# Attention heads at rows 0 and 64 of TensorE, with a new order of each pass, in a two-layer decoder

## Chip, cores, metric

One core of a Trainium2 chip. The metric is the device time of one execution in microseconds. Three runs of the kernel before gave 833.73 us as median (833.41 to 837.83).

## What is computed

The reference is a decoder of two layers over x, 8 sequences of 256 tokens with 128 features. Cut to what matters here, where ln is a layer norm without gain:

```python
x = x + attention(ln(x), ln(x), 16 heads of 8, one shared k and v)      # layer 0, attn
x = x + attention(ln(x), ctx_1024, 16 heads of 8, with biases)          # layer 0, xattn
x = x + sum of the best 2 of 8 experts                                  # layer 0, ffn
x = x + attention and dynamic convolution across sequences              # layer 1, attn
x = x + attention(ln(x), ctx_1024, 16 heads of 8, relative term)        # layer 1, xattn
x = x + the best of 8 gated experts                                     # layer 1, ffn

def attention(q_in, kv_in):                 # per sequence, per head
    scores = q @ k.T / sqrt(8)              # 256 x 256
    return softmax(scores) @ v              # then all heads @ Wo
```

## The kernel before, in words

`build_decoder` runs the phases one after another: `attention_phase` "self_cross" for both attentions of layer 0, the experts, `across_phase`, `attention_phase` "relative" for the second attention of layer 1, the experts again. The change lies in the two attention phases, with what they share.

An item v of an attention phase is one sequence of one attention: the first phase has n = 16, the second 8. Its q and k (128 features by 256 tokens, float32) are cut into three bf16 parts each (`cut`, L436). The spill (L420) writes them to DRAM six times over, so that `load` (L383) can bring them back as `stackQ` and `stackK`: 48 rows of products of parts for each head, 16 heads side by side. Six further rows, from row 48 (`ROW_REL`), hold the relative term or zeros; then zeros follow up to row 96. A bf16 matmul over 96 rows (L725) so gives the scores in nearly float32. It is made twice. The first goes to `maxP` and serves only for the maximum of each query, which VectorE reduces (L631). The maxima are turned (`negm`, L736), negated and cut into two bf16 halves (L636, L638), and SP writes them as rows 96 and 97 of `stackQ` (L433), against rows of ones in `stackK`. The second matmul, over 98 rows (L747), gives the scores less their maxima, transposed, in `scoresP`. ScalarE takes the exponent (L560), and `pv` (L762) multiplies four heads at a time with v, 32 columns of the array for each head. The sum of the exponents comes out of a column of ones in `Vp`. `ot`, `fin`, `read_fin`, `ont`, `out` and `read_out` turn the result, divide, turn back, multiply with Wo and add to `x_all`. `stat`, `root`, `norm`, `xnt`, `qk` and `v` prepare a later item: statistics on VectorE, the root by Newton on GpSimd (L77 to L82), normed rows on VectorE (L610), their turn, and the projections on TensorE.

The order of the work is written out by hand. `attention_steps` makes one list for all engines, and each engine walks it and issues its own kinds. The list is made of passes t (16 steps h each). Step h holds the maxima of head h of item t and the scores of the head that is `SCORES_LAG` = 6 steps behind that of the item before. `TICK` puts every other kind at a step: (7, "qk", 2, 0) is the q and k projection of item t + 2 after step 7 of pass t. `FIRST_TICK` serves pass 0, `DRAIN` the start of the experts' router, and "warm" steps are matmuls on the identity into `scoresP` that only keep TensorE at work.

Every engine works its list in order. TensorE's maxima wait for VectorE two heads back (two banks of `maxP`), its scores for ScalarE three heads back (three banks of `scoresP`). On SP a pass issues in this order: two DMAs with the rows of the maxima, three or four loads, six of the spill in three pairs (each pair waits for its part of the cut), and the weights of an expert. On GpSimd it is the cut (L443 to L446), for the item's bias of the output L501, the root, and pieces of the expert weights (`weights`, L465).

`front` holds the router's normed rows, which lie in two of the `stackQ`. Therefore `across_phase` clears those again (L1997) before it writes the relative rows.

## Time and profile before

| what | value |
|---|---|
| median of three runs | 833.73 us (833.41 to 837.83) |
| profiled execution | 833.86 us |
| its span from first to last instruction | 832.1 us |
| TensorE busy | 694.1 us, 83% of the span |
| VectorE busy | 565.7 us, 68% |
| ScalarE busy | 407.0 us, 49% |
| GpSimd busy | 419.6 us, 50% |
| mean granted clock of TensorE | 0.910 |

The span covers all phases. The first attention phase takes about the first 297 us, the second lies between 574 and 737 us. The rows below give times in microseconds from the start of the span. PE is TensorE, DVE VectorE, ACT ScalarE, POOL GpSimd, SPq the issue of DMAs by SyncE. Durations of matmuls are modelled and overlap, so prices are best taken from the distance of starts. The timeline merges neighbours of one kind: "x2" is two of them, and the second number runs from the start of the first to the end of the last.

### The profile page before, as it was taken

How to read it: one execution, taken by the hardware profiler on the slowest of the kernel's cores; microseconds unless marked ns; L12 is line 12 of the kernel's file. 1: busy time of each engine (PE TensorE's matmuls, PEld its weight loads, DVE VectorE, ACT ScalarE, POOL GpSimd, SP SyncE). 2: the span in 40 equal slices, each digit the busy share in tenths (PEclk: the TensorE clock that was granted, in tenths of full speed). 3: DMA queues.
4: the chain of work that ended last, by engine and by line, in shares of the span. 5: the costliest groups of instructions: out<-in, count | busy, mean ns of one | idle time of the engine just before them, and what ended most of it. 6: DMA issues, size and time to landing. Idle time of an engine off the chain costs nothing. (4 is left out here: it accounts for less than half of the span.)

```text
span 832.1 us, 16407 instructions
## 1 busy us (share of the span) xinstructions
PE 694.1 (83%) x5640; PEld 491.6 (59%) x5640; DVE 565.7 (68%) x1257; ACT 407.0 (49%) x848; POOL 419.6 (50%) x522
## 2 busy tenths in 40 slices
PE   7799999999999986999950766677799999887961
PEld 6456666566665575788840436666556655476751
DVE  5477887788788737445436879994577878735653
ACT  5347767667776711555521441101147766635530
POOL 6332534554551235777744439933444551434774
PEclk9679999999999987999985897879979999978996
DMA  6433434544752020111123100001566633010114
GB/s 175 125 91 82 123 86 97 136 110 94 149 119 41 2 53 12 54 53 52 53 81 83 18 2 0 1 1 52 129 162 136 151 98 59 3 52 20 51 55 123
DMA packets 73149, 62.07 MB, mean 75 GB/s; under 512 B 10058, under 2 KB 65034, under 8 KB 72906
## 3 DMA queue, kind: packets, MB, share of 16 engines
q1 hardware_dynamic: 69102, 52.90, 25.9%
q0 software_dynamic: 3968, 8.13, 3.3%
q8 instruction: 48, 0.79, 0.4%
q14 instruction: 31, 0.25, 0.1%
HBM read 34.39 MB, written 26.18 MB: 73 GB/s over the span
## 5 line engine op out<-in xcount | busy, mean ns | idle before, releaser
L631 DVE TENSOR_REDUCE self_cross_mx<-self_cross_maxP 128x2 f32<-128x512 f32 x256 | 163.1, 681 | 57.4 <-PE self_cross_maxP L725 56.4
L560 ACT ACTIVATE self_cross_prob<-self_cross_scoresP 128x512 f32<-128x512 f32 x256 | 139.7, 603 | 41.0 <-PE self_cross_scoresP L747 40.0
L725 PE MATMUL self_cross_maxP<-stackK,stackQ 96*128 96x256 bf16 x512 | 103.8, 287 | 3.5 <-DVE self_cross_mx L631 1.8
L631 DVE TENSOR_REDUCE relative_mx<-relative_maxP 128x2 f32<-128x512 f32 x128 | 82.0, 683 | 34.4 <-PE relative_maxP L725 34.0
L747 PE MATMUL self_cross_scoresP<-stackQ,stackK 98*128 98x256 bf16 x512 | 98.2, 276 | 3.0 <-DMA stackQ<-self_cross_mparts 2.8
L560 ACT ACTIVATE relative_prob<-relative_scoresP 128x512 f32<-128x512 f32 x128 | 69.8, 599 | 27.4 <-PE relative_scoresP L747 26.8
L443 POOL TENSOR_TENSOR self_cross_parts<-self_cross_qk,self_cross_parts 128x512 bf16<-128x512 f32 x15 | 17.3, 1156 | 119.1 <-ACT self_cross_parts L530 58.7
L1310 POOL DMA_INDIRECT result_rows<-ffn_y,ffn_put x62 | 61.0, 985 | 21.9 <-issue 15.5
L1305 POOL DMA_INDIRECT stackQ<-token_rows,ffn_take x62 | 60.1, 969 | 23.5 <-issue 17.7
L762 PE MATMUL self_cross_outP<-self_cross_prob,Vp 128*32 128x256 f32 x1024 | 69.4, 389 | 1.2 <-ACT self_cross_prob L560 1.2
L1536 DVE TENSOR_TENSOR ffn_hlo<-ffn_hTP,ffn_hhi 128x512 fp32r<-128x512 f32 (+1 forms) x62 | 36.5, 590 | 46.7 <-ACT ffn_hhi L1393 46.7
L747 PEld LDWEIGHTS self_cross_scoresP<-stackQ,stackK 98*128 98x128 bf16 x512 | 44.6, 99 | 36.0 <-issue 13.8
L725 PEld LDWEIGHTS self_cross_maxP<-stackK,stackQ 96*128 96x128 bf16 x512 | 42.8, 101 | 35.3 <-DVE self_cross_mx L631 29.0
L1674 PE MATMUL ffn_yP<-experts_down,ffn_hhi 128*128 x202 | 55.0, 343 | 0.7 <-DVE ffn_hlo L1536 0.6
L725 PE MATMUL relative_maxP<-stackK,stackQ 96*128 96x256 bf16 x256 | 50.9, 283 | 4.6 <-DVE relative_mx L631 2.7
L747 PE MATMUL relative_scoresP<-stackQ,stackK 98*128 98x256 bf16 x256 | 48.9, 278 | 3.4 <-DMA stackQ<-relative_mparts 3.2
L1675 PE MATMUL ffn_yP<-experts_down,ffn_hlo 128*128 x202 | 44.9, 222 | 0.0
L762 PEld LDWEIGHTS self_cross_outP<-self_cross_prob,Vp 128*32 128x32 f32 x1024 | 26.9, 110 | 26.9 <-issue 7.6
L1674 PEld LDWEIGHTS ffn_yP<-experts_down,ffn_hhi 128*128 128x128 f32 x202 | 38.0, 188 | 1.4 <-issue 1.4
L1675 PEld LDWEIGHTS ffn_yP<-experts_down,ffn_hlo 128*128 128x128 f32 x202 | 38.6, 191 | 0.0
L1920 POOL TENSOR_TENSOR across_cproduct<-across_vS,across_taps 128x1024 f32<-128x1024 f32 x16 | 33.9, 2131 | 5.3 <-PE across_convP L2264 5.3
L762 PE MATMUL relative_outP<-relative_prob,Vp 128*32 128x256 f32 x512 | 35.1, 393 | 1.0 <-ACT relative_prob L560 1.0
(354 smaller groups left out, 1581.6 us busy)
## 6 DMA issues: line engine op xcount, KB each, us to landing
stackQ<-part_scratch SPq DMA_DIRECT2D x48, 192.0 KB, 3.4
...
```

The costliest lines, as they stand in the source:

```text
L443: eng.tensor_tensor(parts[:, 1, :, :], qk32[:, :, :], parts[:, 0, :, :], ALU.subtract).then_inc(s_part, 1)
L560: act.activation(prob[q % 2][:, m % QUAD, :, :].rearrange("p b c -> p (b c)"), scoresP[m % SBANKS][:, :, :].rearrange("p b c -> p (b c)"), ...
L631: dve.tensor_reduce(mx[v % 2][:, :, k:k + 1], maxP[m % 2][:, :, :], AX.X, ALU.max).then_inc(s_max, 1)
L725: ins = pe.matmul(maxP[m % 2][:, c, :], stackQ[v % STACKS][0:ROWS_MAX, k, c * P:(c + 1) * P], stackK[v % STACKS][0:ROWS_MAX, head_of(v, k) ...
L747: ins = pe.matmul(scoresP[m % SBANKS][:, c, :], stackK[v % STACKS][:, head_of(v, turn_of(k)), c * P:(c + 1) * P], stackQ[v % STACKS][0:ROW ...
L762: ins = pe.matmul(outP[32 * g:32 * g + 32, k // 2, :], Vp[v % VBUFS][:, c, at:at + VW], prob[k % 2][:, g, c, :], start=(not second and c = ...
L1305: pool.indirect_dma_start(xg[i % GATHERS], None, xtab, bass.IndirectOffsetOnAxis(ap=take[:, i:i + 1], axis=0)).then_inc(s_gather[i % GATHE ...
L1310: pool.indirect_dma_start(ytab, bass.IndirectOffsetOnAxis(ap=put[:, i:i + 1], axis=0), y[i % YBUFS][:, :], None)\
L1536: dve.tensor_tensor(hlo[i % 2][:, :], hTP[i % 2][:, 0:n_down * P], hhi[i % 2][:, :].bitcast(F32), ALU.subtract)\
L1674: pe.matmul(dst[:, 0:2 * P], hhi[i % 2][:, cols], both, start=(k == 0), stop=False, skip_group_check=True)
L1675: ins = pe.matmul(dst[:, 0:P], hlo[i % 2][:, cols], hi, start=False, stop=(gated and k == n_down - 1), skip_group_check=True)
L1920: pool.tensor_tensor(cproduct[m % 2][:, :, :].rearrange("p s (h d) -> p s h d", d=HD), vS[:, :, half, :].rearrange("p s (h d) -> p s h d", ...
```

## The change

It does these things in the attention phases:

- The 16 heads lie in two halves of the rows: heads 0 to 7 from row 0, heads 8 to 15 from row 64, eight side by side. The 54 rows of the maxima and the 56 of the scores contain no filling of zeros. There are four buffers of each stack instead of three.
- Consecutive heads of the maxima and of the scores lie in different halves (`max_head_at`, `head_at`), and with `SCORES_LAG` = 7 the two of one step do so too. TensorE issues their four matmuls in turn: maxima, scores, maxima, scores ("heads").
- `maxP` has three banks and `scoresP` two.
- VectorE splits the maxima before they are turned ("split", after step 15). The turn is a bf16 matmul with 32 columns of weights, ScalarE copies it out.
- Every kind has a new step. `norm` comes a pass ahead, `ont`, `out` and their reads go to the pass after, and one pass more is walked. The root is a kind of its own place.
- In pass 0 three warm matmuls follow each of the first seven steps, and the two warm stretches before it are shorter (44 and 24 for 58 and 40). Wo and the bias of v are loaded in passes 1 to 3 by four DMAs each, in a new order of their rows, and the output's bias is worked out in pass 5.
- The router's rows have memory of their own. The clearing in `across_phase` goes, and the relative rows are written by 16 DMAs instead of 6.

```diff
-ROWS_MAX = 96
-ROW_M = 96
-ROWS_ALL = 98
+ROWS_MAX = ROWS_QK + 6
+ROW_M = ROWS_MAX
+ROWS_ALL = ROW_M + 2
+HALF = 64
+HH = H // 2
...
 VW = 2 * SLOT
 VCOLS = SLOT + H * VW
...
-STACKS = 3
+STACKS = 4
...
-SBANKS = 3
+SBANKS = 2
+MBANKS = 3
...
-SCORES_LAG = 6
+SCORES_LAG = 7
...
 TICK = (
-    (0, "negm", -1, 0),
-    (0, "read_negm", -1, 0),
-    (1, "norm", 2, 0),
-    (2, "pv", -2, 2),
+    (0, "pv", -2, 1),
+    (1, "negm", -1, 0),
+    (1, "read_negm", -1, 0),
+    (2, "ont", -3, 0),
+    (2, "read_ont", -3, 0),
+    (2, "weights", 0, 0),
     (3, "xnt", 2, 0),
     (3, "load", 1, 0),
-    (5, "read_xnt", 2, 0),
-    (7, "qk", 2, 0),
-    (7, "read_qk", 2, 0),
-    (8, "weights", 0, 0),
-    (12, "weights", 0, 1),
-    (13, "weights_in", 1, 0),
-    (7, "ot", -2, 0),
-    (7, "pv", -2, 3),
-    (9, "v", 2, 0),
-    (10, "fin", -2, 0),
-    (10, "read_fin", -2, 0),
-    (10, "stat", 3, 0),
-    (12, "read_v", 2, 0),
-    (12, "pv", -1, 0),
-    (12, "read_ont", -2, 0),
-    (13, "ont", -2, 0),
-    (15, "out", -2, 0),
-    (15, "pv", -1, 1),
-    (15, "read_out", -2, 0),
+    (3, "root", 3, 0),
+    (4, "read_xnt", 2, 0),
+    (4, "out", -3, 0),
+    (5, "read_out", -3, 0),
+    (6, "pv", -2, 2),
+    (8, "pv", -2, 3),
+    (8, "norm", 3, 0),
+    (9, "weights", 0, 1),
+    (10, "qk", 2, 0),
+    (10, "ot", -2, 0),
+    (12, "read_qk", 2, 0),
+    (12, "fin", -2, 0),
+    (13, "read_fin", -2, 0),
+    (13, "pv", -1, 0),
+    (14, "v", 2, 0),
+    (14, "read_v", 2, 0),
+    (14, "weights_in", 1, 0),
+    (15, "split", 0, 0),
+    (15, "stat", 4, 0),
 )
...
-WARM_THIRD = 58
-WARM_LOADS = 40
+WARM_THIRD = 44
+WARM_LOADS = 24
+WARM_MAXIMA = 3
...
 FIRST_TICK = (
-    (0, "norm"),
-    (0, "xnt"),
-    (0, "read_xnt"),
-    (1, "qk"),
-    (1, "read_qk"),
-    (2, "v"),
-    (2, "read_v"),
-    (2, "clear"),
+    (0, "norm", 1),
+    (0, "xnt", 1),
+    (0, "read_xnt", 1),
+    (1, "qk", 1),
+    (1, "read_qk", 1),
+    (1, "norm", 2),
+    (2, "v", 1),
+    (2, "read_v", 1),
+    (2, "clear", 1),
 )
...
-    (0, 1, ("fstat", range(0, 6))),
-    (0, 1, ("froot", range(0, 1))),
-    (0, 11, ("fnorm", range(0, 6))),
-    (1, 0, ("fstat", range(6, 7))),
-    (1, 0, ("froot", range(1, 2))),
+    (0, 6, ("fstat", range(0, 6))),
+    (0, 6, ("froot", range(0, 1))),
+    (0, 12, ("fnorm", range(0, 6))),
     (1, 0, ("fscale", range(0, 6))),
...
-    (1, 5, ("fturn", range(4, 6))),
-    (1, 5, ("fcopy", range(4, 6))),
+    (1, 6, ("fstat", range(6, 7))),
+    (1, 6, ("froot", range(1, 2))),
+    (1, 7, ("fturn", range(4, 6))),
+    (1, 7, ("fcopy", range(4, 6))),
...
+BO_AT = 5
+LATE_WEIGHTS = (
+    (1, 9, "wo", 0),
+    (2, 9, "wo", 1),
+    (3, 9, "bv", 0),
+    (BO_AT, 5, "bvw", 0),
+    (BO_AT, 7, "bo", 0),
+)
+
+
+def head_at(k):
+
+    return HH * (k % 2) + QUAD * (k // HH) + 2 * (k % QUAD // 2) + k // QUAD % 2
+
+
+def group_at(k):
...
+def max_head_at(k):
+
+    return HH * (k % 2) + k // 2
+
+
+def rows_of(head, count):
+
+    return slice(HALF * (head // HH), HALF * (head // HH) + count)
...
-    for t in range(n + 2):
+    for t in range(n + 3):
         for h in range(H):
             m = H * (t - 1) + h - SCORES_LAG
             add("scores", m // H, m % H)
             add("max", t, h)
+            out.append(("heads", t, h))
+            if t == 0 and h < SCORES_LAG:
+                add("warm", 2, WARM_MAXIMA)
...
+            for dt, at, kind, v in LATE_WEIGHTS:
+                if t == dt and at == h:
+                    out.append((kind, v, 0))
...
-        mparts = sb("mparts", [H, 2, S], BF16)
+        mcut = sb("mcut", [P, HALVES, 2, H], BF16)
+        mparts = sb("mparts", [2 * H, S], BF16)
+        ident16 = sb("ident16", [P, P], BF16)
...
-            rows = stackK[i][ROW_M:ROWS_ALL, :, :].rearrange("p h q -> p (h q)").bitcast(F32)
-            eng.memset(rows, ONES_BF16).then_inc(done, 1)
+            eng.memset(stackK[i][:, :, :].rearrange("p h q -> p (h q)").bitcast(F32), ONES_BF16).then_inc(done, 1)
...
+            def by_place(i, k):
+
+                for at, src in ((0, 0), (1, 2), (2, 1), (3, 3)):
+                    sp.dma_start(W[i][k][32 * at:32 * at + 32, :], layers[i][k][32 * src:32 * src + 32, :]).then_inc(s_wo[i], 16)
...
                 for half in range(2):
-                    lo = half * H // 2
-                    sp.dma_start(stackQ[v % STACKS][0:ROWS_QK, lo:lo + H // 2, :],
-                                 scratch[v % 2, 0].rearrange("s (d h) q -> (s d) h q", h=H)[:, lo:lo + H // 2, :])\
+                    lo = half * HH
+                    at = half * HALF
+                    sp.dma_start(stackQ[v % STACKS][at:at + ROWS_QK, :, :],
+                                 scratch[v % 2, 0].rearrange("s (d h) q -> (s d) h q", h=H)[:, lo:lo + HH, :])\
                         .then_inc(s_load[half], 16)
...
+                    nk = 1 if layer(v)["mqa"] else HH
+                    sp.dma_start(stackK[v % STACKS][at:at + ROWS_QK, 0:nk, :],
+                                 scratch[v % 2, 1].rearrange("s (d h) q -> (s d) h q", h=H)[:, lo:lo + nk, :])\
+                        .then_inc(s_load[half], 16)
...
                 elif kind == "read_negm":
-                    sp.wait_ge(s_mlo, v + 1)
+                    sp.wait_ge(s_mparts, v + 1)
                     for c in range(2):
-                        sp.dma_start(stackQ[v % STACKS][ROW_M + c:ROW_M + c + 1, :, :], mparts[:, c, :])\
+                        sp.dma_start(stackQ[v % STACKS][ROW_M + c:HALF + ROW_M + c + 1:HALF, :, :], mparts[H * c:H * c + H, :])\
                             .then_inc(s_mrows, 16)
...
+                        fill_ones(pool, s_kones, 0, 0)
                         for i in range(2):
                             fill_v(pool, s_vones, i, i)
                     if v == 1 and first_load:
-                        for i in range(2):
-                            fill_ones(pool, s_kones, i, i)
+                        fill_ones(pool, s_kones, 1, 1)
...
+                elif kind == "read_negm":
+                    act.wait_ge(s_negm_mm, v + 1)
+                    if v >= 1:
+                        act.wait_ge(s_mrows, 32 * v)
+                    act.activation(mparts[:, :], miscA[0:2 * H, 0:S], ACT.Copy).then_inc(s_mparts, 1)
...
                     dve.wait_ge(s_max_mm, m + 1)
-                    if k == 0 and v >= 2:
-                        dve.wait_ge(s_negm_mm, v - 1)
-                    dve.tensor_reduce(mx[v % 2][:, :, k:k + 1], maxP[m % 2][:, :, :], AX.X, ALU.max).then_inc(s_max, 1)
-                elif kind == "read_negm":
-                    dve.wait_ge(s_negm_mm, v + 1)
+                    at = max_head_at(k)
+                    dve.tensor_reduce(mx[v % 2][:, :, at:at + 1], maxP[m % MBANKS][:, :, :], AX.X, ALU.max).then_inc(s_max, 1)
+                elif kind == "split":
+                    dve.wait_ge(s_max, H * (v + 1))
                     if v >= 1:
-                        dve.wait_ge(s_mrows, 32 * v)
-                    dve.tensor_scalar(mparts[:, 0, :], miscA[0:H, 0:S], -1.0, None, ALU.mult).then_inc(s_mhi, 1)
+                        dve.wait_ge(s_negm_mm, v)
+                    dve.tensor_scalar(mcut[:, :, 0, :], mx[v % 2][:, :, :], -1.0, None, ALU.mult).then_inc(s_mhi, 1)
                     dve.wait_ge(s_mhi, v + 1)
-                    dve.scalar_tensor_tensor(out=mparts[:, 1, :], in0=miscA[0:H, 0:S], scalar=-1.0,
-                                             in1=mparts[:, 0, :], op0=ALU.mult, op1=ALU.subtract).then_inc(s_mlo, 1)
+                    dve.scalar_tensor_tensor(out=mcut[:, :, 1, :], in0=mx[v % 2][:, :, :], scalar=-1.0,
+                                             in1=mcut[:, :, 0, :], op0=ALU.mult, op1=ALU.subtract).then_inc(s_mlo, 1)
...
+            def max_half(m, c):
+                v, k = divmod(m, H)
+                h = max_head_at(k)
+                rows = rows_of(h, ROWS_MAX)
+                return pe.matmul(maxP[m % MBANKS][:, c, :], stackQ[v % STACKS][rows, h % HH, c * P:(c + 1) * P],
+                                 stackK[v % STACKS][rows, keys_of(v, h), :], start=True, stop=True)
+
+            def scores_half(m, c):
+                v, k = divmod(m, H)
+                h = head_at(k)
+                rows = rows_of(h, ROWS_ALL)
+                return pe.matmul(scoresP[m % SBANKS][:, c, :], stackK[v % STACKS][rows, keys_of(v, h), c * P:(c + 1) * P],
+                                 stackQ[v % STACKS][rows, h % HH, :], start=True, stop=True)
+
...
+                elif kind == "heads":
+                    ahead = H * v + k if v < n else None
+                    behind = H * (v - 1) + k - SCORES_LAG
+                    if not 0 <= behind < H * n:
+                        behind = None
+                    if ahead is not None:
+                        if k < 2:
+                            pe.wait_ge(s_load[k], loaded(v))
+                        if ahead >= MBANKS:
+                            pe.wait_ge(s_max, ahead - MBANKS + 1)
+                        max_half(ahead, 0)
+                    if behind is not None:
+                        if behind % H == 0:
+                            if ahead is not None:
+                                max_half(ahead, 1).then_inc(s_max_mm, 1)
+                            pe.wait_ge(s_mrows, 32 * (behind // H + 1))
+                        if behind >= SBANKS:
+                            pe.wait_ge(s_exp, behind - SBANKS + 1)
+                        scores_half(behind, 0)
+                    if ahead is not None and (behind is None or behind % H):
+                        max_half(ahead, 1).then_inc(s_max_mm, 1)
+                    if behind is not None:
+                        scores_half(behind, 1).then_inc(s_scores, 1)
...
-                    pe.wait_ge(s_max, H * (v + 1))
+                    pe.wait_ge(s_mlo, v + 1)
+                    pe.wait_ge(s_ident16, 1)
...
-                        pe.wait_ge(s_onT, v - 1)
+                        pe.wait_ge(s_on, v - 1)
...
-                        ins = pe.transpose(miscA[0:H, c * P:(c + 1) * P], mx[v % 2][:, c, :], ident[:, :])
+                        ins = pe.matmul(miscA[0:2 * H, c * P:(c + 1) * P], mcut[:, c, :, :].rearrange("p a h -> p (a h)"),
+                                        ident16[:, :], start=True, stop=True)
                     ins.then_inc(s_negm_mm, 1)
-                elif kind == "scores":
...
                         for g in range(QUAD):
-                            at = VW * head_of(v, turn_of(QUAD * k + g)) + (0 if second else SLOT)
+                            at = VW * values_of(v, HH * (g // 2) + QUAD * (k // 2) + 2 * (g % 2) + k % 2) + (0 if second else SLOT)
...
                     pe.wait_ge(s_on, v + 1)
+                    pe.wait_ge(s_v, min(v + 5, n))
+                    if v >= 1:
+                        pe.wait_ge(s_x, v)
                     for c in range(HALVES):
-                        ins = pe.transpose(miscA[:, c * P:(c + 1) * P], on[:, c, :], ident[:, :])
+                        ins = pe.transpose(miscB[:, c * P:(c + 1) * P], on[:, c, :], ident[:, :])
...
-        yield ([sb(f"stackQ{i}", [P, H, S], BF16) for i in range(STACKS)],
-               [sb(f"stackK{i}", [ROWS_ALL, H, S], BF16) for i in range(STACKS)],
+        yield ([sb(f"stackQ{i}", [P, HH, S], BF16) for i in range(STACKS)],
```

## Rows read from the trace of the kernel before

**Rows 1.** The page, busy us, share, instructions of each engine

```profile
PE 694.1 (83%) x5640; PEld 491.6 (59%) x5640; DVE 565.7 (68%) x1257; ACT 407.0 (49%) x848; POOL 419.6 (50%) x522
```

**Rows 2.** Window of one pass: busy us of each engine, granted clock, DMA

```profile
core 0: us, PE busy (x) PEld busy (x) DVE busy (x) ACT busy (x) POOL busy (x), PEclk, DMA share, GB/s
...
217.30:232.80 15.50, 15.38 (x153) 9.62 (x151) 12.78 (x27) 11.39 (x25) 8.06 (x12) 1.00 0.52 107
```

**Rows 3.** Source view of L736: duration ns, first and last start us

```profile
L736 PE MATMUL self_cross_miscA<-ident,self_cross_mx x32: 270/272/421, 44.0 to 275.7; 128*16 128x128 f32 x32
...
L736 PE MATMUL relative_miscA<-ident,relative_mx x16: 270/272/421, 604.3 to 710.7; 128*16 128x128 f32 x16
```

**Rows 4.** Timeline of TensorE, 217.2 to 262 us

```profile
217.27 0.38 PE L736 MATMUL self_cross_miscA<-ident,self_cross_mx 128*16 128x128 f32 x2
217.49 0.38 PE L747 MATMUL self_cross_scoresP<-stackQ,stackK 98*128 98x256 bf16 x2
217.71 0.38 PE L725 MATMUL self_cross_maxP<-stackK,stackQ 96*128 96x256 bf16 x2
...
222.72 0.60 PE L706 MATMUL self_cross_miscB<-self_cross_xnT,self_cross_wq 128*128 128x256 f32 x2
223.15 0.59 PE L707 MATMUL self_cross_miscB<-ctxT_sb,self_cross_wk 128*128 128x256 f32 x2
223.67 1.07 PE L762 MATMUL self_cross_outP<-self_cross_prob,Vp 128*32 128x256 f32 x16
224.68 0.39 PE L747 MATMUL self_cross_scoresP<-stackQ,stackK 98*128 98x256 bf16 x2
...
261.89 0.38 PE L736 MATMUL self_cross_miscA<-ident,self_cross_mx 128*16 128x128 f32 x2
```

**Rows 5.** Timeline of VectorE, 217.2 to 233 us

```profile
218.08 0.40 DVE L636 TENSOR_SCALAR self_cross_mparts<-self_cross_miscA 16x256 bf16<-16x256 f32 x1
...
218.86 0.67 DVE L631 TENSOR_REDUCE self_cross_mx<-self_cross_maxP 128x2 f32<-128x512 f32 x1
219.45 0.58 DVE L610 TENSOR_SCALAR self_cross_xn<-x_all,self_cross_mv,self_cross_rstd 128x128 f32<-128x128 f32 x2
219.97 3.66 DVE L631 TENSOR_REDUCE self_cross_mx<-self_cross_maxP 128x2 f32<-128x512 f32 x6
...
227.26 0.35 DVE L645 RECIPROCAL self_cross_rec<-self_cross_miscA 128x32 f32<-128x32 f32 x1
...
228.66 3.09 DVE L631 TENSOR_REDUCE self_cross_mx<-self_cross_maxP 128x2 f32<-128x512 f32 x5
231.67 0.41 DVE L656 TENSOR_TENSOR x_all<-self_cross_miscB,x_all 128x256 f32<-128x256 f32 x1
```

**Rows 6.** Timeline of ScalarE, 217.2 to 233 us

```profile
223.78 0.47 ACT L529 ACTIVATE self_cross_qk<-self_cross_miscB,self_cross_bq 128x256 f32<-128x256 f32 x1 [0.59 <-PE self_cross_miscB L707]
```

**Rows 7.** Timeline of GpSimd, 217.2 to 233 us

```profile
225.43 1.16 POOL L443 TENSOR_TENSOR self_cross_parts<-self_cross_qk,self_cross_parts 128x512 bf16<-128x512 f32 x1 [6.81 <-ACT self_cross_parts L530]
...
227.78 1.16 POOL L446 TENSOR_TENSOR self_cross_parts<-self_cross_r,self_cross_parts 128x512 bf16<-128x512 f32 x1
...
232.87 1.27 POOL L910 TENSOR_TENSOR experts_up_lo<-self_cross_raw,experts_up_hi 128x512 fp32r<-128x512 f32 x1
```

**Rows 8.** Timeline of the SP queue, 222 to 237 us

```profile
225.44 4.39 SPq L420 DMA_DIRECT2D part_scratch<-self_cross_parts  x6
234.48 1.15 SPq L433 DMA_DIRECT2D stackQ<-self_cross_mparts  x2
```

**Rows 9.** Source view of L433, the rows of the maxima

```profile
DMA to landing us min/median/max: 1.8/1.8/3.9
```

**Rows 10.** Window in the first pass, columns as in rows 2

```profile
30.00:40.00 10.00, 8.59 (x32) 5.10 (x32) 4.72 (x8) 5.31 (x7) 5.04 (x5) 0.50 0.52 140
```

**Rows 11.** Timeline of all engines, 22.5 to 27 us

```profile
23.17 0.38 PE L725 MATMUL self_cross_maxP<-stackK,stackQ 96*128 96x256 bf16 x2
...
26.57 0.69 DVE L631 TENSOR_REDUCE self_cross_mx<-self_cross_maxP 128x2 f32<-128x512 f32 x1 [0.84 <-PE self_cross_maxP L725]
```

167 lines of the change are left out of this document (68 added, 99 removed).

## The prediction

> **What bounds the kernel now.** I read the busy shares first. TensorE leads with 694.1 us, VectorE has 565.7, ScalarE and GpSimd about half the span [rows 1]. A share over the whole span mixes stages, so I then cut one pass out of the first attention phase. In it TensorE is busy 15.38 of 15.50 us at full clock, VectorE 12.8, ScalarE 11.4, GpSimd 8.1 [rows 2]. The reader is to see that VectorE has nearly 3 us of room in a pass and TensorE has none. A pass is told by its one turn of maxima (L736): 44.0 to 275.6 us is 15 intervals in the first phase, 15.4 us each, and 604.3 to 710.7 is 7 in the second, 15.2 us each [rows 3].
>
> TensorE's pass adds up from starts, since reported durations (0.38 us) overlap. A head costs 0.22 us for two matmuls of the maxima and 0.22 for two of the scores, so 16 heads cost 7.0 us. The q and k projection takes 0.86. One pv (16 matmuls) takes 1.01 us to the next start, and 0.09 more before it (0.52 from L707 to it, where two such matmuls need 0.43): four pv cost 4.4. The small blocks go at 0.11 a matmul, as the turn of maxima does (0.22 for two): xnt 2, v 4, fin 4, ont 2, out 4, negm 2, so 18 matmuls, 2.0 us [rows 4]. Sum 14.3 of 15.5: the remaining 1.2 us are waits, most for VectorE, whose reductions follow each other at 0.60 us.
>
> VectorE's own pass: sixteen reductions at 0.60 are 9.6 us; normed rows 0.52; the halves of the maxima 0.78 (218.08 to 218.86); reciprocal, on and statistics 1.40 (227.26 to 228.66); residual 0.4. Sum 12.7 [rows 5].
>
> **The change, part by part.**
>
> *Heads in two 64-row halves.* Maxima and scores contract over 54 and 56 rows that lie at row 0 or row 64. At each step the head of the maxima lies in one half and that of the scores in the other (7 steps of lag are odd), and their matmuls are issued in turn, to different banks. If the two run side by side, a step costs two times 0.11, not four. No matmul of the trace lies in one half of the rows. The nearest row is pv, where four matmuls with 32 columns each share the array: sixteen of 256 columns end in 1.01 us, which one after another at 0.215 (L706 and L707, two in 0.43) would be 3.4 [rows 4]. That is 3.4 times as fast, so I take full pairing: 7.0 becomes 3.5 us, gain 3.5. The bounds are 0 (no pairing) and 3.5.
>
> *Changes of the array's shape.* Entering pv costs 0.09 us and leaving it about 0.15 (1.01 less four times 0.215), 0.24 together, while the turn of maxima, which stays in full rows, costs nothing extra (0.22 for its two) [rows 4]. Now the heads themselves have another shape than the seven small blocks (negm, ont, xnt, out, qk, fin, v), which were free. At pv's price minus a little overlap, 0.2 each, that is 1.5 us a pass; the ends are 0 (the row of negm) and 1.7. The Trainium skill (TensorEngine Tiling (Array Packing), Key Properties) speaks against the change here: it says that a switch of tiling mode drains TensorE. By that rule all seven pay and TensorE needs the 12.3 us below; by the row of negm none does, TensorE needs 10.8, and VectorE bounds alone.
>
> TensorE after: 14.3 - 3.5 + 1.5 = 12.3 us.
>
> *Turn of maxima.* VectorE now splits the maxima before they are turned, on 128x32 values, and the turn's result is copied by ScalarE. VectorE loses 0.78 us and gains two small operations. Their price is not in the trace; bounds are 0.2 (two of the aggregates, 0.10 apart in the 1.40 us stretch) and 0.8 (as now), I take 0.4. VectorE after: 12.3 us. ScalarE gains one copy, 0.3 to 0.4 us, to under 12: covered by its 4 us of room; without that cover each pass would be longer by it.
>
> *Three banks for maxima, two for scores.* The maxima may run three reductions (1.8 us) ahead, which covers a pv and a small block. The scores lose a bank, but ScalarE is free about 3 us of each pass [rows 2], and a scores matmul waits only for the exp two heads back. I cost this at nothing; if that cover is gone, TensorE stands still while ScalarE copies q and k (1.65 us from 223.78 to GpSimd's start at 225.43 [rows 6, 7]), less the one head that is ahead: up to 1 us a pass.
>
> *Places.* The q and k projection moves from step 7 to 10 and its copy to 12, pv to 0, 6, 8 and 13, ont and out into the next pass, so that the phase has one pass more in its drain, with only these in it: they ran at the end of the pass before, and the chain fin, on, ont, out is as long. Zero. The SP queue gets one DMA more per pass with shared keys, four per late weight in passes 1 to 3, and the relative rows come in 16 issues instead of 6. At about 0.45 us of issue each they fit, as SP issues some 7 us per pass of 15.5 (4.4 for the spills, 1.2 for the maxima, the loads 0.4 each) [rows 8].
>
> Both engines stand at 12.3 us. They run coupled through three banks, and TensorE now waits for the split before negm. I keep about the waits of now, 1.0 us: **a pass of 13.3 us**, 2.1 less than 15.4. Regular passes are 13 intervals in the first phase and 5 in the second: 18 x 2.1 = 38 us. The last two of each phase (13.7 us by 261.89 to 275.6 [rows 3, 4]) have no projection, norm or statistics: VectorE needs 11.1 and I take 11.8, 4 x 1.9 = 8 us.
>
> *First passes.* From 30 to 40 us the clock granted is 0.50, the 1.2 GHz level, after TensorE had waited for load and bias chains; the bias of out and its wait sit before the second maximum (first maximum on TensorE at 23.17, second reduction only at 26.57) [rows 10, 11]. The change moves that to pass 5 and puts three fillers after each of the first seven heads. The first phase's pass 0 lasts 20.8 us (23.2 to 44.0), its later ones 15.4; I take 4 us of the difference of 5.4, and 1 us for the 30 fillers fewer ahead of the second phase's first maximum, which wait for the same loads; 0 and 8 together are the ends.
>
> Sum: 38 + 8 + 5 = 51. The profiled execution took 833.86 us (span 832.1), the median of three is 833.73, so the sum stands against the median as well: **about 783 us**.
>
> **The rivals.**
>
> *A chain through GpSimd and SP becomes the bound.* From ScalarE's first copy of q and k (223.78) to the end of the last spill's issue (225.44 + 4.39) are 6.05 us [rows 6, 8]. Behind it on SP stand the rows of the maxima, two issues of 1.15 us together and 1.8 to land [rows 8, 9]: to the landing of the second some 8.4 us. Before, the copy was at step 7 and the same stretch had 15 steps. Now it begins after step 12 and the scores need those rows at step 23: 10.5 steps of 0.83 are 8.7 us. GpSimd's own turn (the cut 3.5 from 225.43, then bias, a weight piece and root until 232.87 [rows 7]) must end before norm at step 24: 9.1 us after the copy's start against about 9.5. Both just fit. If one misses, by landings like the 3.9 us seen [rows 9], a pass becomes 14.3: 18 x 1.0 = 18 us less gain, 801 us. For it: the margins of 0.2 to 0.5 us. Against: steps 12 to 23 hold three pv and are longer than the mean.
>
> *Slower: the halves don't pair, the changes of shape cost.* Then TensorE has 14.3 + 1.5 = 15.8 plus 0.8 of waits, 16.6: 18 x 1.2 + 4 x 0.6 = 24 us more, less about 2 of the first passes: 856 us. It decides where a pair of matmuls takes over 0.17 us (3.5 us saved over 32 pairs are 0.11 each; 1.5 us of shape changes eat 0.05). For it: two weight loads of 128 columns must now fit into 0.11 us. Against: pv's four.
>
> *The change doesn't do what it says.* The pairing holds only where nothing waits, and half of it is lost to order: pass 15.3, 18 x 0.1 and the last and first passes give 1 to 3 us: 831 us. For it: a trace of before has no such pair. Against: order holds both matmuls of a pair free of waits but for one semaphore each.
>
> **How the numbers follow.** Forecast 0.62, chain 0.20, no pairing 0.12, nothing 0.06. The lower end is a VectorE-bound pass of 12.4 us: 18 x 0.9 = 16 below 783, 767. The upper takes in the chain at 801 and one that costs 0.8 us more a pass, 815. No pairing lies outside. A measurement of this kernel can tell 0.5% from no change: faster 0.83, same 0.05, slower 0.12.
>
> **What would show it.** Starts of a maxima and a scores matmul some 10 ns apart, next pair 0.11 later. About 0.1 us more before and after each small block. Turns of maxima 13.3 us apart, VectorE busy over 90% of a pass. No full SP wait before the scores at step 7; if TensorE waits there for the rows of the maxima, the chain is the bound. Clock 1.00 from about 25 us on. Wrong would be: starts 0.11 apart one by one; a pass over 14 us with GpSimd or SP named; the clock at 1.2 GHz in regular passes.

## The result, and the profile after

The kernel after the change takes 821.1 us (median of four runs, 816.4 to 825.6) against 834.1 of the kernel before on the same chip: a ratio of 0.984, 95% interval 0.980 to 0.988. That is 13 us faster. The forecast was 783 us, 767 to 815: the sign held, the size did not, and the measured time lies above the range. The profiled execution took 825.6 us; its span of 823.9 us is 8.2 us shorter than that of the profiled one of before.

First the page of the kernel after: busy time, then two of its costliest groups (busy, mean ns of one, idle time before them and what ended it).

```profile
PE 661.7 (80%) x5609; PEld 423.0 (51%) x5622; DVE 573.3 (70%) x1258; ACT 402.6 (49%) x870; POOL 419.0 (51%) x522
...
L716 PE MATMUL self_cross_maxP<-stackK,stackQ 54*128 54x256 bf16 x512 | 96.3, 291 | 10.1 <-DVE self_cross_mx L683 8.4
...
L723 PE MATMUL self_cross_scoresP<-stackQ,stackK 56*128 56x256 bf16 x512 | 92.0, 289 | 12.7 <-DMA stackQ<-self_cross_mparts 9.5
```

TensorE is busy 32 us less than in [rows 1], and the kernel is 8 us shorter: the rest has become idle time. The two groups name what ended it: the rows of the maxima, a DMA into stackQ, and VectorE's reductions.

The turn of maxima (now L816) marks the passes, as in [rows 3].

```profile
L816 PE MATMUL self_cross_miscA<-self_cross_ident,self_cross_mcut x32: 219/229/314, 39.7 to 263.3; 128*32 128x128 bf16 x32
...
L816 PE MATMUL relative_miscA<-relative_ident,relative_mcut x16: 219/229/314, 600.7 to 696.7; 128*32 128x128 bf16 x16
```

The 15 intervals of the first phase mean 14.9 us (15.4 before), the seven of the second 13.7. The mean hides two kinds. These are the starts' differences, in order, worked out from each trace; those of e1 and e2, experiments below, stand beside them:

```
after, first phase:   16.2 12.5 12.6 16.0 13.3 16.7 13.3 18.3 13.3 18.6 13.3 16.9 13.0 17.1 12.4
e1 (weights early):   16.2 12.4 12.5 12.6 13.3 13.3 13.3 13.3 13.3 13.3 13.3 13.3 13.0 13.2 12.4
e2 (weights late):    16.2 12.5 12.6 12.6 13.3 21.3 13.3 20.5 13.3 20.9 13.3 20.6 12.9 13.2 12.4
after, second phase:  14.9 13.3 13.3 14.7 14.2 13.3 12.4
e1, second phase:     13.0 13.1 12.6 12.6 12.6 12.4 12.4
```

From the fourth interval on every second pass of the kernel after is 13.0 to 13.3 us, the forecast's size, and every other one 16.0 to 18.6. The long ones follow the load of an expert's weights, which comes once in two passes in the first phase (512 KB) and in every pass of the second (384 KB). Here is such a place: SP's queue (start, length of the issues), then TensorE, GpSimd and VectorE.

```profile
204.93 0.81 SPq L464 DMA_DIRECT2D part_scratch<-self_cross_parts  x2
205.78 0.43 SPq L477 DMA_DIRECT2D self_cross_raw<-experts  x1
206.25 1.07 SPq L481 DMA_DIRECT2D stackQ<-self_cross_mparts  x2
```
```profile
208.40 0.39 PE L716 MATMUL self_cross_maxP<-stackK,stackQ 54*128 54x256 bf16 x2
210.51 0.40 PE L723 MATMUL self_cross_scoresP<-stackQ,stackK 56*128 56x256 bf16 x4 [1.72 <-DMA stackQ<-self_cross_mparts]
```
```profile
209.90 1.04 POOL L977 TENSOR_TENSOR experts_up_hi<-self_cross_raw,self_cross_one 128x512 fp32r<-128x512 f32 x1 [4.31 <-DMA self_cross_raw<-experts]
...
212.91 0.19 POOL L85 TENSOR_TENSOR self_cross_rstd<-self_cross_rstd,self_cross_nt 128x2 f32<-128x2 f32 x1
213.18 1.27 POOL L980 TENSOR_TENSOR experts_up_lo<-self_cross_raw,experts_up_hi 128x512 fp32r<-128x512 f32 x1
```
```profile
213.14 1.65 DVE L662 TENSOR_SCALAR self_cross_xn<-x_all,self_cross_mv,self_cross_rstd 128x128 f32<-128x128 f32 x2 [1.29 <-POOL self_cross_rstd L85]
```

The kernel before had the same order in SP's queue, with gaps in it:

```profile
214.31 0.43 SPq L429 DMA_DIRECT2D self_cross_raw<-experts  x1
218.95 1.15 SPq L433 DMA_DIRECT2D stackQ<-self_cross_mparts  x2
```

The reader is to see two chains from one cause. The spills of q and k now end late, since their copy moved from step 7 to 12; the 512 KB of weights are issued at 205.78 right behind the last of them, and 0.5 us ahead of the two small transfers of the maxima's rows, where before they had 4.6 us. TensorE, which was ready at 208.8, stands still for those rows until 210.51, 4.3 us after SP took up the first of them; by the issues here and the 1.8 us of [rows 9] 2.9 would do. And GpSimd, whose first weight piece stands ahead of its root, waits 4.31 us for the weights, so that root and normed rows are late, and the two operations of L662 take 1.65 us beside GpSimd's L980 (0.58 for the same two in [rows 5]).

The third cost is the clock. The windows are, in order: up to that wait, behind it, then the drains of the two phases, from the last turn of maxima to the first matmul of the router, in the kernel after and in the kernel before (columns: busy time by engine, granted clock, DMA share, GB/s).

```profile
203.80:210.00 6.20, 4.71 (x52) 2.22 (x48) 5.82 (x14) 4.14 (x9) 1.89 (x3) 1.00 0.65 175
210.00:216.00 6.00, 5.49 (x44) 2.68 (x45) 3.56 (x6) 3.02 (x6) 3.87 (x8) 0.72 0.47 104
...
263.30:293.00 29.70, 25.19 (x215) 13.31 (x215) 12.77 (x54) 14.33 (x28) 5.11 (x13) 0.89 0.00 1
696.70:730.40 33.70, 26.56 (x216) 13.86 (x215) 16.26 (x67) 14.64 (x30) 11.09 (x30) 0.80 0.01 2
```
```profile
275.60:299.30 23.70, 20.59 (x210) 12.89 (x208) 13.06 (x55) 13.27 (x26) 5.11 (x13) 1.00 0.01 2
710.50:738.60 28.10, 22.35 (x211) 13.72 (x209) 16.51 (x67) 13.65 (x28) 11.02 (x30) 0.94 0.01 1
```

After TensorE had stood for 1.72 us a part of the stretch was granted at the 1.2 GHz level (0.72 in the mean). And the drains take 29.7 and 33.7 us, where before they took 23.7 and 28.1: 11.6 us more, costed at nothing.

### The profile page after: what moved, and what is told of

It reads as the page before. It is cut to its first block and busy times, and to the rows that moved or that the text cites. A ratio compares the mean times of both kernels' runs of the same rounds, so it can differ in the third digit from the quotient of the medians.

```text
span 823.9 us, 16400 instructions
## 1 busy us (share of the span) xinstructions
PE 661.7 (80%) x5609; PEld 423.0 (51%) x5622; DVE 573.3 (70%) x1258; ACT 402.6 (49%) x870; POOL 419.0 (51%) x522
## 5 line engine op out<-in xcount | busy, mean ns | idle before, releaser
L683 DVE TENSOR_REDUCE self_cross_mx<-self_cross_maxP 128x2 f32<-128x512 f32 x256 | 162.9, 685 | 33.9 <-PE self_cross_maxP L716 32.9
L609 ACT ACTIVATE self_cross_prob<-self_cross_scoresP 128x512 f32<-128x512 f32 x256 | 142.9, 597 | 62.0 <-PE self_cross_scoresP L723 59.5
L716 PE MATMUL self_cross_maxP<-stackK,stackQ 54*128 54x256 bf16 x512 | 96.3, 291 | 10.1 <-DVE self_cross_mx L683 8.4
L723 PE MATMUL self_cross_scoresP<-stackQ,stackK 56*128 56x256 bf16 x512 | 92.0, 289 | 12.7 <-DMA stackQ<-self_cross_mparts 9.5
L609 ACT ACTIVATE relative_prob<-relative_scoresP 128x512 f32<-128x512 f32 x128 | 71.5, 597 | 32.3 <-PE relative_scoresP L723 31.6
L830 PE MATMUL self_cross_outP<-self_cross_prob,Vp 128*32 128x256 f32 x1024 | 75.8, 418 | 0.0
L1380 POOL DMA_INDIRECT result_rows<-ffn_y,ffn_put x62 | 61.0, 984 | 21.8 <-issue 14.9
L1375 POOL DMA_INDIRECT ffn_front_xn<-token_rows,ffn_take x62 | 60.1, 969 | 23.5 <-issue 17.7
L716 PEld LDWEIGHTS self_cross_maxP<-stackK,stackQ 54*128 54x128 bf16 x512 | 35.4, 97 | 62.0 <-DVE self_cross_mx L683 36.8
L716 PE MATMUL relative_maxP<-stackK,stackQ 54*128 54x256 bf16 x256 | 48.0, 291 | 4.5 <-DMA stackK<-part_scratch 3.0
L723 PE MATMUL relative_scoresP<-stackQ,stackK 56*128 56x256 bf16 x256 | 45.1, 287 | 6.3 <-ACT relative_prob L609 3.0
L723 PEld LDWEIGHTS self_cross_scoresP<-stackQ,stackK 56*128 56x128 bf16 x512 | 31.8, 97 | 24.6 <-DMA stackQ<-self_cross_mparts 11.2
L830 PEld LDWEIGHTS self_cross_outP<-self_cross_prob,Vp 128*32 128x32 f32 x1024 | 28.2, 115 | 27.9 <-issue 17.2
```

Source lines behind the costliest of these rows:

```text
L609: act.activation(prob[q % 2][:, group_at(k), :, :].rearrange("p b c -> p (b c)"), scoresP[m % SBANKS][:, :, :].rearrange("p b c -> p (b c) ...
L683: dve.tensor_reduce(mx[v % 2][:, :, at:at + 1], maxP[m % MBANKS][:, :, :], AX.X, ALU.max).then_inc(s_max, 1)
L716: return pe.matmul(maxP[m % MBANKS][:, c, :], stackQ[v % STACKS][rows, h % HH, c * P:(c + 1) * P], stackK[v % STACKS][rows, keys_of(v, h), ...
L723: return pe.matmul(scoresP[m % SBANKS][:, c, :], stackK[v % STACKS][rows, keys_of(v, h), c * P:(c + 1) * P], stackQ[v % STACKS][rows, h % ...
L830: ins = pe.matmul(outP[32 * g:32 * g + 32, k // 2, :], Vp[v % VBUFS][:, c, at:at + VW], prob[k % 2][:, g, c, :], start=(not second and c = ...
L1375: pool.indirect_dma_start(xg[i % GATHERS], None, xtab, bass.IndirectOffsetOnAxis(ap=take[:, i:i + 1], axis=0)).then_inc(s_gather[i % GATHE ...
```

## The experiments

All ratios are to the kernel before, run beside the experiment on one chip; the kernel after stands at 0.984.

**e1. The load of the weights at another step.**

```diff
-    (14, "weights_in", 1, 0),
+    (4, "weights_in", 1, 0),
```

> The load of an expert's weights is issued at step 4, behind the load of the stacks, instead of at step 14 behind the last spill; nothing else changes. Theory (weights ahead of the rows of the maxima): the long passes, 16.0 to 18.6 us after each expert load in the first phase (seven) and 14.2 to 14.9 in the second (three), are made by that transfer alone, through TensorE's wait for the rows of the maxima and GpSimd's wait for the weights. All passes come to 13.0 to 13.5 us, 30.6 us less in all: 788 to 795 us against 821. Rival (the chain from the copy of q and k has no slack by itself): the long passes only fall to some 15 us, 805 to 812. Second rival (it was the clock alone): no change of passes, 818 to 824.

The load now stands behind the load of the stacks and the root of step 3. 790.7 us, ratio 0.945 (0.940 to 0.949), inside the theory's 788 to 795. The table above shows every long pass gone. Two windows of whole passes, one of the layer without biases and one with, and one step pair in TensorE's timeline:

```profile
79.70:92.30 12.60, 12.60 (x155) 6.68 (x151) 12.09 (x24) 10.81 (x23) 5.79 (x6) 1.00 0.35 102
132.20:145.50 13.30, 12.81 (x152) 6.57 (x150) 12.65 (x28) 11.58 (x25) 8.13 (x13) 1.00 0.48 121
```
```profile
134.16 0.28 PE L716 MATMUL self_cross_maxP<-stackK,stackQ 54*128 54x256 bf16 x1
134.16 0.28 PE L723 MATMUL self_cross_scoresP<-stackQ,stackK 56*128 56x256 bf16 x1
134.28 0.27 PE L716 MATMUL self_cross_maxP<-stackK,stackQ 54*128 54x256 bf16 x1
134.28 0.27 PE L723 MATMUL self_cross_scoresP<-stackQ,stackK 56*128 56x256 bf16 x1
134.48 0.71 PE L859 MATMUL self_cross_miscB<-self_cross_wo,self_cross_onT 128*128 128x128 f32 x4
135.13 0.28 PE L716 MATMUL self_cross_maxP<-stackK,stackQ 54*128 54x256 bf16 x1
```

In the pass without biases TensorE is busy in 12.60 of 12.60 us: it bounds the pass, without a wait. A maxima and a scores matmul start 3 to 4 ns apart, the next pair 0.12 later, so the halves pair in full. Before the out block (L859) lie 0.20 us instead of 0.11, and behind it 0.21 of its 0.64.

**e2. The load of the weights behind the rows of the maxima.**

```diff
-    (14, "weights_in", 1, 0),
     (1, "read_negm", -1, 0),
+    (1, "weights_in", 0, 0),
...
-                if at == h and (kind not in ("stat", "root") or t + dv >= B):
+                if at == h and (kind not in ("stat", "root") or t + dv >= B) and (kind, t) != ("weights_in", 0):
```

> The load of an expert's weights goes behind the rows of the maxima, at step 1 of the pass that uses it. TensorE's wait for the rows (1.3 to 2.4 us at ten places) must vanish; GpSimd still waits for the weights ahead of its root, so VectorE's normed rows stay late. If the rows' wait carries most of the cost: 16 to 22 us less, 799 to 805. If GpSimd's wait and the late norm carry it: at most 5 us less, 816 to 822, and odd passes stay at 16 us. If the clock falls after any stall, both: 808 to 814.

823.4 us, ratio 0.985 (0.979 to 0.991): no gain over the kernel after. The nearest value is the second, and it was too mild: the odd passes did not stay at 16 us. The table above splits the effect, since GpSimd has a root only from pass 5 on. In the passes without one the interval that was 16.0 became 12.6: the rows of the maxima alone had cost that. In those with a root it became 20.5 to 21.3. One window of a pass with a root, then the longest wait of GpSimd and of TensorE in it:

```profile
105.40:126.70 21.30, 15.31 (x155) 7.42 (x151) 14.44 (x28) 12.47 (x26) 10.07 (x14) 0.84 0.38 100
```
```profile
113.07 1.04 POOL L977 TENSOR_TENSOR experts_up_hi<-self_cross_raw,self_cross_one 128x512 fp32r<-128x512 f32 x1 [6.67 <-DMA self_cross_raw<-experts]
```
```profile
118.60 0.39 PE L716 MATMUL self_cross_maxP<-stackK,stackQ 54*128 54x256 bf16 x1 [5.16 <-DVE self_cross_mx L683]
```

GpSimd waits 6.67 us, VectorE then for the root, with the reductions queued behind its normed rows, and TensorE 5.16 for a free bank of maxima. Both chains are real, and by e1 the load has a slot that hurts neither.

**e3. GpSimd's root ahead of the weight pieces**, the load left where the change has it.

```diff
-    (2, "weights", 0, 0),
     (3, "root", 3, 0),
+    (3, "weights", 0, 0),
```

> GpSimd takes the root ahead of the first two weight pieces; the load of the weights stays ahead of the rows of the maxima. The rows' wait must stay (about 2 us at 85, 115, 145, 176, 208 and 238 us); VectorE's wait for the root and its 1.39 us operation beside GpSimd go. If the rows' wait carries most: 4 to 10 us less, 811 to 817. If GpSimd's wait carries it: 16 to 22 us less, 799 to 805.

815.0 us, ratio 0.971 (0.965 to 0.977), 11 us under the kernel after by the ratios. The first value of the expectation, or just beyond it: the long passes with a root fell to 14.7 to 17.0 us, and the rows' wait stayed (1.06 us up to 146.96, 1.16 up to 175.09, and 2.92 at the longest).

```profile
141.10:155.80 14.70, 13.16 (x153) 6.64 (x151) 13.37 (x28) 11.58 (x25) 8.13 (x13) 1.00 0.59 144
```

From the second to the last turn of maxima of the first phase it took 198.6 us (56.8 to 255.4), where the kernel after took 207.3 and e1 182.5. So of the 24.8 us that the misplaced load costs there, some 9 go with GpSimd's order. Some 16 are left in a kernel in which TensorE waits for the rows of the maxima once in every long pass; that they hang on the rows, as the 3.4 us of the pass without a root do by e2, is an argument, since the run with both changes, the root first and the load behind the rows, was not made. The expectation had named the same order of sizes.

**e4. The order in the drain.**

```diff
-    (0, 12, ("fnorm", range(0, 6))),
+    (0, 13, ("fnorm", range(0, 6))),
```

> In the drain VectorE reads fin of the last pass but one before the normed rows of the next phase's front, not after them (step 13 instead of 12). Theory (order in the drain): TensorE's wait of 2.0 us for on at 276.0 and the fall of the clock behind it (0.66 from 277 to 284 us) go, in both phases: 4 to 8 us less, 813 to 817. Rival (the drain is longer for its additional pass, whatever the order): 0 to 1.5 us less, 819.5 to 821.

820.6 us, ratio 0.980 (0.975 to 0.985): the intervals overlap, so it is not told apart from the kernel after, and the time is the rival's. The wait it aimed at is this one, in the kernel after, on VectorE and on TensorE:

```profile
274.12 3.17 DVE L1066 TENSOR_SCALAR ffn_front_xn<-x_all,ffn_front_mv,ffn_front_rstd 128x128 f32<-128x128 f32 x12 [3.91 <-POOL ffn_front_rstd L85]
277.19 0.35 DVE L697 RECIPROCAL self_cross_rec<-self_cross_miscA 128x32 f32<-128x32 f32 x1
```
```profile
278.06 0.44 PE L851 MATMUL self_cross_miscB<-ident,self_cross_on 128*128 128x128 f32 x2 [1.75 <-DVE self_cross_on L701]
```

Twelve normed rows of the next front wait 3.91 us for GpSimd's root and stand in VectorE's queue ahead of the last pass's reciprocal. With the swap the wait for on left, but the root was as late as ever, and the turn of the front stands ahead of on's. The first drain took 27.7 us instead of 29.7, and the second 33.3 instead of 33.7. That is no proof of a gain, since the same drain takes 26.8 to 29.8 us in the profiles of the kernels that left it unchanged (after, e1, e2, e3, e6, e8, e9).

**e5. Maxima and scores from the same half** (on e1).

```diff
 def max_head_at(k):
...
-    return HH * (k % 2) + k // 2
+    return HH * (1 - k % 2) + k // 2
...
-                            pe.wait_ge(s_load[k], loaded(v))
+                            pe.wait_ge(s_load[1 - k], loaded(v))
```

> On top of e1 the maxima take their heads from the same half of the rows as the scores of the same step (the order of heads of the maxima is shifted by one), everything else as in e1: the price of pairing. Theory (a step's two pairs run one after another): starts 0.11 us apart one by one, TensorE needs 3.5 us more a pass; from passes of 12.5 and 13.3 us to 15.8 to 16.6 us, so 22 passes times 3.0 = 66 us more than e1: 845 to 870 us. Rival (the passes are bound by VectorE or by the chain, and matmuls overlap anyway): under 20 us more, 790 to 810.

850.8 us, ratio 1.021 (1.014 to 1.029): slower than before the change, 64 us behind e1 by the ratios. The price is in the expected 845 to 870, but the passes are not: 14.3 us in the layer with biases, not 15.8 to 16.6. TensorE's timeline shows why. A lone step between small blocks, then two steps in a row:

```profile
173.36 0.28 PE L716 MATMUL self_cross_maxP<-stackK,stackQ 54*128 54x256 bf16 x1
173.48 0.27 PE L723 MATMUL self_cross_scoresP<-stackQ,stackK 56*128 56x256 bf16 x1
173.59 0.27 PE L716 MATMUL self_cross_maxP<-stackK,stackQ 54*128 54x256 bf16 x1
173.70 0.27 PE L723 MATMUL self_cross_scoresP<-stackQ,stackK 56*128 56x256 bf16 x1
...
174.54 0.29 PE L716 MATMUL self_cross_maxP<-stackK,stackQ 54*128 54x256 bf16 x2
174.66 0.29 PE L723 MATMUL self_cross_scoresP<-stackQ,stackK 56*128 56x256 bf16 x2
174.78 0.28 PE L716 MATMUL self_cross_maxP<-stackK,stackQ 54*128 54x256 bf16 x2
```

The lone step runs one by one, 0.11 us apart, as expected. In the two steps in a row eight matmuls start within 0.36 us, because the next step's maxima lie in the other half than this step's scores and run beside them. So the edit undoes the pairing only at the six steps that stand alone between small blocks: 0.54 us instead of 0.32, 1.3 together. The five double steps take 0.56 to 0.66 where e1 has 0.54 to 0.65, 0.3 together. That is nearly all of the 1.7 us from the 12.6 that TensorE needs in e1 to 14.3. Elsewhere passes took 15.5 to 18.6 us: there TensorE waited up to 1.3 us for VectorE's split, and the clock was 0.81 and 0.89 in the windows of two such passes. The split itself had become slower:

```profile
90.76 1.18 DVE L688 TENSOR_SCALAR self_cross_mcut<-self_cross_mx 128x32 bf16<-128x32 f32 x1
91.97 0.97 DVE L690 SCALAR_TENSOR_TENSOR self_cross_mcut<-self_cross_mx,self_cross_mcut 128x32 bf16<-128x32 f32 x1
```

In the regular passes of e1 the two take 0.3 to 0.5 and 0.2 us. In e5 they had moved beside other pieces of GpSimd's work (its L494 and L977). So the lone steps cost some 1.7 us in each of 22 passes, an estimate of 37 of the 64 us. Beside them the traces show this split and the clock behind it, and that the sum fell into the expected range is luck. No kernel here has the pairing undone in all 16 steps.

**e6. Three banks for scores, two for maxima** (on e1).

```diff
-SBANKS = 2
-MBANKS = 3
+SBANKS = 3
+MBANKS = 2
```

> On top of e1: three banks for the scores and two for the maxima, as before the change. Theory (the third bank of the maxima covers a pv and a small block): passes 0.3 to 1.0 us longer each, and the drain of each phase 1 to 3 us shorter, since there only scores run (waits for the exp of 0.4 to 0.9 us at four places of the drain go): 793 to 806 us. Rival (the third bank is worth nothing): passes unchanged, 785 to 789.

810.6 us, ratio 0.974 (0.968 to 0.979): 24 us behind e1 by the ratios, above the 793 to 806 expected. Passes are 13.2 and 14.3 us instead of 12.6 and 13.3. The wait sits behind the turn of maxima:

```profile
127.31 0.28 PE L716 MATMUL self_cross_maxP<-stackK,stackQ 54*128 54x256 bf16 x1 [0.97 <-DVE self_cross_mx L683]
```

The second half of the theory fell: the first drain is as long as in e1 (28.2 us), so the bank that the scores lost is not what lengthened it.

**e7 and e10. The front's statistics in the drain** (on e1; e10 is the same kernel again).

```diff
-    (0, 6, ("fstat", range(0, 6))),
+    (0, 1, ("fstat", range(0, 5))),
+    (0, 6, ("fstat", range(5, 6))),
     (0, 6, ("froot", range(0, 1))),
-    (0, 12, ("fnorm", range(0, 6))),
+    (0, 13, ("fnorm", range(0, 6))),
```

> On top of e1, in the drain: statistics of five of the six units at step 1, the sixth and the root at step 6, the normed rows behind the read of fin (step 13). The root of the front (3.7 us on GpSimd from 244.4 in e1) then starts some 3 us sooner, and neither fin nor on waits. Theory (VectorE's order in the drain): the wait of 2.0 us and the clock of 0.76 behind it go, the stretch from the last turn of maxima to the end of the phase falls from 28.2 to 24 to 26 us: 782 to 787 us. Rival (two banks of scores and the longer chain keep the drain): no more than 1 us less, 789 to 791.

> The kernel of e1 again, beside the next one on one chip, so that the drain's share can be read: 0.940 to 0.949 of the kernel before.

> The kernel of e7 again. In the profiles its two drains took 25.0 and 27.7 us against 28.2 and 33.3 in e1, 8.8 us less together. Theory (all of that reaches the end): 7 to 10 us under e9. Rival (the clock's falls move elsewhere and give some of it back): 3 to 6 us under e9.

e7 took 782.2 us (ratio 0.941, 0.935 to 0.946), in the theory's range but only 3 us under e1 by the ratios; its first drain took 25.0 us. On one chip e9, which is e1 again, took 789.7 (0.947, 0.943 to 0.950) and e10 783.4 (0.940, 0.936 to 0.943): 6.3 us less, in the rival's range of 3 to 6 or just above it. The drains of e9, then of e10:

```profile
237.00:263.80 26.80, 22.24 (x216) 12.34 (x215) 12.71 (x54) 14.35 (x28) 5.13 (x13) 1.00 0.00 1
662.10:695.70 33.60, 26.47 (x215) 13.80 (x215) 16.16 (x66) 14.55 (x30) 11.02 (x30) 0.85 0.01 2
```
```profile
238.20:263.20 25.00, 22.23 (x215) 12.34 (x214) 12.25 (x52) 14.18 (x28) 5.11 (x13) 1.00 0.00 1
659.30:689.20 29.90, 25.00 (x216) 13.39 (x215) 15.63 (x63) 14.41 (x30) 10.96 (x30) 0.89 0.01 2
```

5.5 us less in the drains of these two profiles (the first drain took 25.0 us in e7 and e12 as well, but 27.7 in e11). 25.0 and 29.9 are still 1.3 and 1.8 us more than the 23.7 and 28.1 of before; one block of on and out more per drain and the changes of shape are in the timeline, but no experiment parted them. This kernel (e7 and e10) is the fastest of all, 0.955 of the kernel after by the ratios.

**e8. The weights from ScalarE's queue** (on the kernel after, at its step 14).

```diff
-                elif kind == "weights_in" and v % (n // E) == 0:
+                elif kind == "weights_in" and v == 0:
...
+                elif kind == "weights_in" and v and v % (n // E) == 0:
...
+                    act.dma_start(raw[e % 2][:, :], experts.dram[e, :, 0:experts.cols]).then_inc(s_raw[e % 2], 16)
```

> The kernel after the change, with the loads of the experts' weights issued by ScalarE at step 14 instead of by SP: the same transfer at nearly the same time, not ahead of the rows of the maxima in SP's own queue. Theory (it is the order in SP's queue that delays the rows): rows land 1.8 us after issue, passes 13.3 us, 788 to 800. Rival (the transfer takes the DMA engines, whatever the queue): rows land 3 to 4 us after issue, long passes stay at 15 us or more, 805 to 822.

789.0 us, ratio 0.946 (0.940 to 0.952), the long passes gone (none over 14.2 us behind the first): the theory's time, yet not its mechanism. ScalarE comes to the load at 186.45, while SP's spills have only begun, so the transfer starts 3.8 us ahead of the rows instead of 0.5. From the timeline SP's issues, and from the source view of the spills the time to their landing over the whole run:

```profile
185.74 4.50 SPq L464 DMA_DIRECT2D part_scratch<-self_cross_parts  x6
190.28 1.08 SPq L481 DMA_DIRECT2D stackQ<-self_cross_mparts  x2
```
```profile
DMA to landing us min/median/max: 1.6/2.4/5.4
```

The three spills that SP issued right behind ScalarE's load took 3.9 to 5.4 us to land, the same three in passes without a load 2.1 to 2.4. So the transfer delays what is issued behind it in another queue as well; the spills have the slack for it and the rows of the maxima do not. So the moment counts: e1, early and in SP's own queue, gives nearly the same time. A load from ScalarE's queue at the old moment was not run. The Trainium skill (DMA: Bandwidth & Descriptors, Issuing engines are not separate DMA queues) says that transfers of any issuing engine run on the same 16 DMA engines and interleave; the landing times of e8 agree.

**e11. No fillers in the first maxima** (on e10).

```diff
-WARM_MAXIMA = 3
+WARM_MAXIMA = 0
```

> On top of e10, without the three fillers behind each of the first seven maxima of a phase: what they are worth. Theory of the forecast (they keep the clock up): the first passes lose 2 to 4 us. Rival (the clock is at 1.2 GHz from 26 us on in spite of them, so they only take time): 0 to 2 us less. Second phase the same way.

784.2 us, ratio 0.940 (0.935 to 0.944): no difference from e10, the rival's value. The same stretch of the first pass in e10 and in e11:

```profile
27.00:33.00 6.00, 5.61 (x37) 2.60 (x36) 5.16 (x9) 2.50 (x5) 5.16 (x5) 1.00 0.47 133
33.00:40.00 7.00, 4.58 (x25) 1.86 (x24) 6.93 (x12) 1.49 (x4) 5.67 (x5) 0.71 0.63 176
```
```profile
27.00:33.00 6.00, 5.64 (x22) 2.27 (x22) 4.74 (x9) 2.34 (x4) 4.96 (x5) 0.50 0.53 141
33.00:40.00 7.00, 4.69 (x23) 2.25 (x21) 5.61 (x10) 1.27 (x3) 4.54 (x5) 0.50 0.55 159
```

The fillers do raise the granted clock (1.00 and 0.71 against 0.50), and it buys nothing: the second turn of maxima starts at 53.6 us with them and at 52.9 without (the first at 38.6 and 39.9).

**e12. Two turns side by side** (on e10).

```diff
     (2, "read_ont", -3, 0),
-    (3, "xnt", 2, 0),
+    (2, "xnt", 2, 0),
```

> On top of e10, the turn of the normed rows (xnt) stands right behind the turn of on (ont) at step 2 instead of at step 3: one change of the array's shape fewer in and out. Theory (a change costs 0.09 going in and 0.10 coming out, and TensorE has no idle time in a pass): 0.19 to 0.24 us less a pass, 22 passes: 4 to 5 us under e10. Rival (the pass is bound elsewhere, or xnt now waits for the copy of the turned maxima, 0.3 to 0.5 us): no gain, or up to 5 us more.

787.4 us, ratio 0.943 (0.939 to 0.947): no gain. The passes went from 12.6 to 12.8 us without biases and from 13.3 to 13.2 with.

```profile
135.78 0.44 PE L852 MATMUL self_cross_miscB<-ident,self_cross_on 128*128 128x128 f32 x2
136.37 0.41 PE L751 MATMUL self_cross_miscA<-ident,self_cross_xn 128*128 128x128 f32 x2 [0.15 <-ACT self_cross_mparts L623]
```

The two blocks now follow each other in full rows, but the second waits for ScalarE's copy of the turned maxima, as the rival had it: 0.43 us from the last turn of on to it, where 0.20 would go to a change of shape. What was saved went into that wait.

## Why the forecast missed

**The bound and the sum of TensorE: right, within 0.3 us.** Pairing was forecast at 3.5 us a pass in full, shape changes at 0.2 each for seven blocks, TensorE at 12.3. With nothing in the way it needs 12.56 (e1), all of it busy. A change costs 0.09 going in and 0.10 coming out, which is the 0.2 of the forecast. The Trainium skill (TensorEngine Tiling (Array Packing), Key Properties) says that a change of tiling mode drains TensorE. The in and out of e1 agree, and the block of negm, which in the kernel before stayed free at 0.11 a start, does so no more (0.20 in, 0.15 out).

**Waits of 1.0 us a pass: half right.** Undisturbed passes are 12.5 us in the layer without biases and in the second phase (no waits), and 13.3 with biases (0.35 more behind the turn of on, most of it a wait for a reduction, and 0.28 ahead of v, where TensorE waits for ScalarE's four copies of q and k). VectorE, put at 12.3, is busy 12.1 us without biases and 12.65 with; its split, put at 0.4 us, takes 0.6 to 0.8 from its start to its end. The intervals of e10 sum to 49.7 us less than before; 45 were forecast.

**"Places ... Zero" is the step that failed.** It named the moves of q and k, pv, ont and out, and counted issues on SP, but passed over the load of the weights: read_qk went from step 7 to 12 and weights_in only from 13 to 14, so the 512 KB, which had stood 4.6 us ahead of the rows of the maxima, came to stand 0.5 us ahead of them. Size: 0.984 against 0.945 to 0.947 in e1 and e9, 3.8 to 4.0% or 31 to 33 us. In the first phase e3 takes back some 9 us of it, by GpSimd's weight piece behind its root, and some 16 stay with the wait for the rows. Time at the 1.2 GHz level is part of these (the clock was 0.72 behind the wait of 1.72 us shown above, and 1.00 in the pass of e3 with one of 1.06); no run parts its share.

**The first rival had the right wire and the wrong load on it.** It said that the rows of the maxima would land 8.4 us after the copy where 8.7 were to be had, and that landings such as 3.9 us would tip it. It left out that the weights are issued in between: their issue alone, 0.43 us, is more than the 0.3 of slack. In passes without a load the chain held, as e1 shows. With one TensorE waited 1.1 to 2.1 us in the first phase, and then the pass lost not 1.0 us but 3.4 to 5.3 against e1, for three costs came together. Priced at 801 us, it was too cheap by 20.

**The drains were costed at nothing.** "The chain fin, on, ont, out is as long" held for the chain, not for its neighbours. The front's statistics had moved from step 1 to 6, behind the residual of the item before, so root, normed rows and then the reciprocal became late. 11.6 us in the profiles; e10 against e9 gives back 6.3 of the time.

**The first passes.** The first phase's first turn came 4.3 us sooner (4 forecast), and that it fits is in part luck. 2.0 of it lie ahead of the first maxima (21.2 us, and 23.2 in [rows 11]), where nothing was forecast for this phase, and 2.3 in the pass itself. The clock is not the reason: by e11 the fillers are worth nothing, and the granted clock still falls (0.71 in the row of e10, where 1.00 was forecast from 25 us on). The second phase's first turn lies 34.4 us behind its start, 33.9 before (1 us of gain forecast): its first maxima come 1.8 us sooner there, but the pass behind them takes 18.0 us instead of 15.7. No run shows why.

**Three banks.** Costed at nothing beside the waits; e6, which takes the third bank from the maxima and gives it to the scores, is 24 us slower. In the drain, where only scores run, the third scores bank brought nothing. What either bank is worth alone was not run.

The ledger of the two profiles, in us saved, forecast in brackets: first phase up to its first turn 4.3 (4), its intervals 8.0 (31), its drain -6.0 (0), between the phases -2.3 (0), second phase's start -0.5 (1), its intervals 10.3 (14), its drain -5.6 (0): 8 in all (50, and 51 by the rounded terms). With the load of the weights and the statistics of the front moved, the sum came to 49.2 in the profile of e10 and the time to 783.4 us. That this meets the forecast's 783 is luck: the intervals and the first turn gained some 6 us more than forecast, and the drains and the stretch between the phases took as much away. What stays open: what the 2.3 us between the phases are, why the second phase's first pass is longer, and what holds the drains of e10 at 1.3 and 1.8 us above those of before. None of these was tried.
